# The X filter of a channel in four transfers instead of one, and a channel's x in one transfer instead of two

## The chip, the cores and the metric

The kernel runs on one core of a Trainium2 chip. The metric is the time of one execution on the device in microseconds, lower is better. It is given as the median of three runs.

## The reference

The input x has 4 images of 64 channels of 256 x 256 float32. Two small networks make a filter each for rows and columns (hx and hy, 256 taps by 64 channels), and each channel of each image is convolved causally with the outer product of its two filters, by way of an FFT in the reference. A bias times x is added.

```python
hx = _implicit_filter(z, Xw1, Xb1, Xw2, Xb2, Xw3, Xb3, Xwo, Xfreq, t, deltas)   # sin layers, times a decay
hy = _implicit_filter(z, Yw1, Yb1, Yw2, Yb2, Yw3, Yb3, Ywo, Yfreq, t, deltas)
k = jnp.einsum('ijk,imk->ijmk', hx, hy)[0]
k = jnp.transpose(k, (2, 0, 1))
fft_size = 2 * L
k_f = jnp.fft.rfft2(k, s=(fft_size, fft_size)) / fft_size
u_f = jnp.fft.rfft2(x.astype(jnp.float32), s=(fft_size, fft_size))
y = jnp.fft.irfft2(u_f * k_f, s=(fft_size, fft_size))[..., :L, :L]
out = y + x * bias[:, None, None]
```

## The kernel before

The convolution is separable, so it is done as two products with Toeplitz matrices of the filters, channel by channel (64 channels). The kernel first computes the filters on TensorE, VectorE and ScalarE and stores them, reversed and with zeros behind, into a DRAM tensor of 384 values a row (grev, in the trace filters_reversed). A Toeplitz tile is then a load whose rows overlap: partition p reads 256 values from position p on.

Per channel there are two filter tiles in t_stage, of 128 partitions by 256 values each (128 KB). The Y filter (load_t_y, L164) has 128 shifted rows. The X filter (load_t_x, L160) has 32 shifted rows, and the same 32 for each of the four images, since stage 1 works in four row groups of 32 partitions, one for an image. It is one DMA, whose source has the dimensions [0, 4], [1, 32], [1, 256] (step, size).

x is loaded for stage 1 as x_raw (8 blocks of 32 rows by 256 columns of each image, 1 MB a channel, in two DMAs of 512 KB, one for each half of the blocks; load_x, L144), and once more, turned, as x_side for the bias term (two DMAs of 512 KB, load_side). The output leaves in two DMAs of 512 KB (store_y). x_raw, t_stage, x_side and y_out are buffered for four channels (TURN).

ScalarE rounds the filter tiles and the first three blocks of x to a reduced float32 (t_hi at L331, x_hi at L337), copies a slice of the filter (t_raw, L332), and, once stage 1 is done, z to z_hi (L343, four copies). VectorE makes the remainders t_lo (L406), x_lo (L412) and z_lo (L419, four), and finishes the output with the bias term (L431, four). TensorE runs stage 1 of channel c + 1 (L257, psz) and then stage 2 of channel c (L295 to L297, psy). Stage 1 waits until z_lo of the channel before it has been made, as psz is single.

Each engine's program is in order and written out: per channel ScalarE does split_t(c + 2), split_x(c + 2), then the four z_hi copies of channel c + 1; VectorE the same splits, split_z of c + 1 and finish_y of c. All DMAs are issued on SP's queue. In its loop (L203 to L218) SP waits for stage 1 and the splits of channel c, issues the filters and x of channel c + 4 into the freed buffers, and then, twice, waits for half of the output of channel c, stores it and issues the x_side of channel c + 4. Each DMA adds 16 to its semaphore when it is complete.

In the start SP issues the x of the first two channels, stores the filters, issues the two X filters and the two Y filters of channels 0 and 1 (L188 to L192), and then the rest of the first four channels.

Of the kernel before, what the change touches and what calls it, by code (L numbers as in the profile page):

```python
# [13 lines left out]
P = 128  # L14
# [14 lines left out]
TILE = 32  # L29
SUBS = 8  # L30
# [4 lines left out]
TURN = 4  # L35
# [15 lines left out]
def build_program(nc, x, xt, networks, bias, decay, out, E, ORDER, S):  # L51
# [3 lines left out]
    GROW = S + P  # L55
    IMAGES = P // TILE
    assert S == SUBS * TILE and IMAGES == 4

    grev = nc.dram_tensor("filters_reversed", (P, GROW), F32, kind="Internal").ap()

    with ExitStack() as ctx:
        def sb(name, shape, dt=F32):
            return ctx.enter_context(nc.sbuf_tensor(name, shape, dt))

        def sem(name):
            return ctx.enter_context(nc.semaphore(name))
# [20 lines left out]
        x_raw = sb("x_raw", [P, TURN, SUBS, S])  # L87
# [9 lines left out]
        t_stage = sb("t_stage", [P, TURN, 2, S])  # L97
# [19 lines left out]
        x_landed = [sem(f"x_landed{c}") for c in range(TURN)]  # L117
        side_landed = [sem(f"side_landed{q}") for q in range(PAIRS)]
        t_landed = [sem(f"t_landed{c}") for c in range(TURN)]
        t_first_landed = sem("t_first_landed")  # L120
# [20 lines left out]

        @block.sync
        def _(sp):
            def load_x(i, q):  # L144

                c, half = q // 2, slice(q % 2 * SUBS // 2, (q % 2 + 1) * SUBS // 2)
                src = x[bass.ds(TURN * i + c, 1), q % 2, :, :].rearrange("o p e -> p (o e)")
                sp.dma_start(x_raw[:, c, half, :].rearrange("p u j -> p (u j)"), src).then_inc(x_landed[c], 16)  # L148

            def load_side(i, q):  # L150
                src = xt[bass.ds(TURN * i + q // 2, 1), q % 2, :, :].rearrange("o p e -> p (o e)")
                dst = x_side[:, q, :, :, :].rearrange("p h a r -> p (h a r)")
                sp.dma_start(dst, src).then_inc(side_landed[q], 16)  # L153

            def store_y(i, q):
                channel = TURN * i + q // 2
                dst = out[bass.ds(channel, 1), q % 2, :, :].rearrange("o p e -> p (o e)")
                sp.dma_start(dst, y_out[:, q, :, :, :].rearrange("p a k j -> p (a k j)")).then_inc(y_stored[q], 16)  # L158

            def load_t_x(i, c, landed):  # L160
                src = bass.AP(grev.tensor, (TURN * i + c) * GROW, [[0, IMAGES], [1, TILE], [1, S]])
                sp.dma_start(t_stage[:, c, 0, :], src).then_inc(landed, 16)  # L162

            def load_t_y(i, c):  # L164
                src = bass.AP(grev.tensor, (C + TURN * i + c) * GROW, [[1, P], [1, S]])
                sp.dma_start(t_stage[:, c, 1, :], src).then_inc(t_landed[c], 16)  # L166

            def store_rows(f):
                for g, part in enumerate(halves):
                    dst = bass.AP(grev.tensor, f * C * GROW + g * H, [[GROW, C], [1, H]])  # L170
                    sp.dma_start(dst, grow[part, f, :]).then_inc(rows_stored[f], 16)

            for f in range(2):
                sp.dma_start(nets[:, f, :], networks[f, :, :]).then_inc(nets_landed[f], 16)
            sp.dma_start(decay_sb[:, :, :].rearrange("p f k -> p (f k)"), decay).then_inc(tables_landed, 16)
            sp.wait_ge(idle_ready, 1)
            dst = bass.AP(grev.tensor, S, [[GROW, P], [1, P]])
            sp.dma_start(dst, idle[:, 0:2 * P].bitcast(F32)).then_inc(zeros_stored, 16)
            sp.dma_start(bias_bc[:, :], bias.partition_broadcast(P)).then_inc(bias_landed, 16)
            for q in range(4):  # L180
                load_x(0, q)
            sp.wait_ge(rows_ready[0], 1)
            store_rows(0)
            sp.wait_ge(rows_ready[1], 1)
            store_rows(1)
            sp.wait_ge(zeros_stored, 16)
            sp.wait_ge(rows_stored[0], 32)
            load_t_x(0, 0, t_first_landed)  # L188
            load_t_x(0, 1, t_landed[1])
            sp.wait_ge(rows_stored[1], 32)  # L190
            load_t_y(0, 0)
            load_t_y(0, 1)  # L192
            for c in range(2, TURN):
                load_x(0, 2 * c)
                load_side(0, 2 * c - 4)
                load_x(0, 2 * c + 1)
                load_side(0, 2 * c - 3)
                load_t_x(0, c, t_landed[c])
                load_t_y(0, c)
            for q in range(PAIRS - 4, PAIRS):  # L200
                load_side(0, q)

            def iteration(i, last):  # L203
                for c in range(TURN):
                    if not last:

                        sp.wait_ge(t_split, TURN * i + c + 1)
                        sp.wait_ge(z_product, TURN * i + c + 1)
                        sp.wait_ge(t_raw_done, TURN * i + c + 1)
                        load_t_x(i + 1, c, t_landed[c])  # L210
                        load_t_y(i + 1, c)
                        load_x(i + 1, 2 * c)
                        load_x(i + 1, 2 * c + 1)
                    for q in (2 * c, 2 * c + 1):
                        sp.wait_ge(y_done, 2 * PAIRS * i + 2 * q + 6)  # L215
                        store_y(i, q)
                        if not last:
                            load_side(i + 1, q)  # L218

            with sp.Fori(0, ITERS - 1) as i:  # L220
                iteration(i, False)
            iteration(ITERS - 1, True)
            for q in range(PAIRS):
                sp.wait_ge(y_stored[q], 16 * (ITERS + 1))
# [95 lines left out]
        @block.scalar  # L320
        def _(act):
            for l in range(LAYERS):
                for f in range(2):
                    act.wait_ge(mlp_reduced[f], l + 1)
                    nc.scalar.activation(hidden[:, f, :], reduced[:, f, :], ACT.Sin,
                                         scale=2.0 * PI_INSIDE).then_inc(mlp_sine[f], 1)

            def split_t(i, c):
                k = c % TURN
                act.wait_ge(t_landed[k], 32 * (i + c // TURN) + (32 if k else 16))  # L330
                nc.scalar.copy(t_hi[:, k, :, :], t_stage[:, k, :, :]).then_inc(t_hi_done, 1)  # L331
                nc.scalar.copy(t_raw[:, k, :], t_stage[:, k, 0, SPLIT * TILE:S]).then_inc(t_raw_done, 1)  # L332

            def split_x(i, c):
                k = c % TURN
                act.wait_ge(x_landed[k], 32 * (i + c // TURN + 1))
                nc.scalar.copy(x_hi[:, c % 2, :, :], x_raw[:, k, 0:SPLIT, :]).then_inc(x_hi_done, 1)  # L337

            def evacuate(i, c, bank):
                act.wait_ge(z_product, TURN * i + c + 1)  # L340
                for q in range(2):
                    for a in range(2):
                        nc.scalar.copy(z_hi[:, c % 2, q, :, a, :], bank[:, q, a, :, :]).then_inc(z_hi_done, 1)  # L343

            split_x(0, 0)
            split_x(0, 1)
            act.wait_ge(t_first_landed, 16)
            nc.scalar.copy(t_hi[:, 0, 0, :], t_stage[:, 0, 0, :]).then_inc(first_hi, 1)
            nc.scalar.copy(t_raw[:, 0, :], t_stage[:, 0, 0, SPLIT * TILE:S]).then_inc(t_raw_done, 1)
            act.wait_ge(t_landed[0], 16)  # L350
            nc.scalar.copy(t_hi[:, 0, 1, :], t_stage[:, 0, 1, :]).then_inc(t_hi_done, 1)
            split_t(0, 1)
            evacuate(0, 0, psy)

            def iteration(i, last):
                for c in range(TURN):
                    if not last or c + 2 < TURN:
                        split_t(i, c + 2)
                        split_x(i, c + 2)
                    if not last or c + 1 < TURN:  # L360
                        evacuate(i, c + 1, psz)

            with act.Fori(0, ITERS - 1) as i:
                iteration(i, False)
            iteration(ITERS - 1, True)
# [145 lines left out]
```

## Time and profile before

| | us |
|---|---|
| median of 3 runs | 653.37 |
| lowest and highest of them | 649.6, 654.28 |
| the profiled execution | 653.89 |
| its span, first to last instruction | 652.1 |

The groups below come from one profiled execution. Times are microseconds from the start of the span unless marked ns. PE is TensorE's matmuls and PEld its weight loads (beside the matmuls), DVE is VectorE, ACT ScalarE, SP SyncE and SPq its queue with the DMA issues. L and a number is a line of the kernel. A busy PE is not PE at its peak, since matmuls are pipelined.

### The profile page before, as it was taken

Reading aid. Unit: us, or ns where it says so; the run is one execution under the profiler, and the core shown is the slowest. Engines: PE = TensorE matmul, PEld = TensorE weight load, DVE = VectorE, ACT = ScalarE, POOL = GpSimd, SP = SyncE. Lnnn points to the kernel's source line nnn. Section 1 sums busy time; section 2 is a strip of 40 time slices with the busy share of each in tenths; the row PEclk is TensorE's granted clock in tenths of the full one; section 3 lists DMA queues with packets and bytes.
Section 4 is the critical chain, followed back from the end, with each engine's and each line's share of the span. In section 5 each row is a group of like instructions: output and inputs, shape, how many; then the busy total and the mean of one; then the engine's idle time right before and its main releaser. Section 6 shows DMA issues by size and latency. Waiting matters only on the chain.

```text
span 652.1 us, 25989 instructions
## 1 busy us (share of the span) xinstructions
PE 590.8 (91%) x10951; PEld 508.2 (78%) x10951; DVE 435.4 (67%) x670; ACT 235.6 (36%) x456; POOL 0.2 (0%) x4
## 2 busy tenths in 40 slices
PE   8699999999989889999989999989989889989887
PEld 2598888877877878877877877877877778878775
DVE  5258776676676676676676676676675766776775
ACT  2234434234234234234334334334334234334231
POOL 0000000000000000000000000000000000000000
PEclk9789999999999999999999999999999999999999
DMA  5899999999999999999999999999999999999974
GB/s 171 248 344 367 356 347 344 326 367 338 347 352 350 347 354 338 350 368 351 347 358 352 331 366 344 336 358 343 338 343 321 354 332 352 367 340 356 354 286 195
DMA packets 74014, 219.10 MB, mean 336 GB/s; under 512 B 7696, under 2 KB 24848, under 8 KB 74000
## 3 DMA queue, kind: packets, MB, share of 16 engines
q1 hardware_dynamic: 74000, 218.89, 95.2%
q8 instruction: 11, 0.18, 0.1%
q14 instruction: 3, 0.02, 0.0%
HBM read 151.56 MB, written 67.31 MB: 336 GB/s over the span
## 4 chain that ended last, share of the span: by engine, by line
SPq 75%; issue 10%; PE 9%; DMA 3%; DVE 2%; ACT 0%; DVEq 0%
SPq L166 23%; SPq L148 18%; SPq L158 14%; SPq L153 13%; SPq L162 6%; PE psz L257 4%; DMA x_raw<-x_dram 2%; PE psy L257 1%; DVE z_lo L419 1%; PE psy L230 1%; PE psy L295 1%; PE psy L296 1%; PE psy L297 1%; DMA t_stage<-filters_reversed 1%; SPq L215 1%
## 5 line engine op out<-in xcount | busy, mean ns | idle before, releaser
L431 DVE SCALAR_TENSOR_TENSOR y_out<-x_side,bias_bc,psy 128x512 f32<-128x512 f32 x256 | 174.0, 744 | 1.1 <-PE psy L297 1.0
L419 DVE TENSOR_TENSOR z_lo<-psz,z_hi 128x512 fp32r<-128x512 f32 x252 | 156.2, 683 | 20.5 <-ACT z_hi L343 20.5
L295 PE MATMUL psy<-z_hi,t_hi 128*128 128x512 f32 x384 | 156.9, 409 | 0.3 <-DVE y_out L431 0.3
L257 PE MATMUL psz<-t_raw,x_raw 32*128 32x32 f32 (+4 forms) x5040 | 155.2, 273 | 0.2 <-issue 0.2
L257 PEld LDWEIGHTS psz<-t_raw,x_raw 32*128 32x128 f32 x5040 | 153.6, 188 | 0.4 <-issue 0.4
L296 PE MATMUL psy<-z_hi,t_lo 128*128 128x512 f32 x384 | 150.3, 391 | 0.0
L297 PE MATMUL psy<-z_lo,t_hi 128*128 128x512 f32 x384 | 149.7, 390 | 0.0
L257 PE MATMUL psz<-t_hi,x_hi 32*128 32x256 f32 x1512 | 96.0, 288 | 52.1 <-DVE z_lo L419 52.1
L412 DVE TENSOR_TENSOR x_lo<-x_raw,x_hi 128x768 fp32r<-128x768 f32 x64 | 61.2, 958 | 121.5 <-ACT x_hi L337 121.5
L343 ACT CAST z_hi<-psz 128x512 fp32r<-128x512 f32 x252 | 128.8, 597 | 35.7 <-PE psz L257 35.7
L257 PEld LDWEIGHTS psz<-t_hi,x_hi 32*128 32x128 f32 x1512 | 75.1, 187 | 77.7 <-DVE z_lo L419 71.3
L331 ACT CAST t_hi<-t_stage 128x512 fp32r<-128x512 f32 x63 | 39.1, 621 | 243.8 <-DMA t_stage<-filters_reversed 243.8
L337 ACT CAST x_hi<-x_raw 128x768 fp32r<-128x768 f32 x64 | 53.4, 835 | 104.8 <-DMA x_raw<-x_dram 104.8
L257 PE MATMUL psz<-t_hi,x_lo 32*128 32x256 f32 x1512 | 89.0, 274 | 0.0
L295 PEld LDWEIGHTS psy<-z_hi,t_hi 128*128 128x128 f32 x384 | 72.0, 187 | 16.8 <-issue 0.7
L297 PEld LDWEIGHTS psy<-z_lo,t_hi 128*128 128x128 f32 x384 | 72.1, 188 | 15.8
L296 PEld LDWEIGHTS psy<-z_hi,t_lo 128*128 128x128 f32 x384 | 72.2, 188 | 12.9
L406 DVE TENSOR_TENSOR t_lo<-t_stage,t_hi 128x512 fp32r<-128x512 f32 x63 | 43.6, 692 | 53.5 <-ACT t_hi L331 53.5
L257 PEld LDWEIGHTS psz<-t_hi,x_lo 32*128 32x128 f32 x1512 | 75.5, 188 | 0.0
L257 PE MATMUL psz<-t_lo,x_hi 32*128 32x256 f32 x1512 | 54.3, 274 | 0.0
L257 PEld LDWEIGHTS psz<-t_lo,x_hi 32*128 32x128 f32 x1512 | 49.1, 188 | 0.0
L332 ACT COPY t_raw<-t_stage 128x160 f32<-128x160 f32 x63 | 20.3, 322 | 0.0
(34 smaller groups left out, 60.9 us busy)
## 6 DMA issues: line engine op xcount, KB each, us to landing
x_raw<-x_dram SPq DMA_DIRECT2D x128, 512.0 KB, 8.1
x_side<-x_turned_dram SPq DMA_DIRECT2D x128, 512.0 KB, 11.9
out_dram<-y_out SPq DMA_DIRECT2D x128, 512.0 KB, 11.4
t_stage<-filters_reversed SPq DMA_DIRECT2D x128, 128.0 KB
nets<-networks SPq DMA_DIRECT2D x2, 194.0 KB, 2.5
decay_sb<-decay SPq DMA_DIRECT2D x1, 128.0 KB, 2.9
filters_reversed<-grow SPq DMA_DIRECT2D x4, 32.0 KB, 1.9
filters_reversed<-idle SPq DMA_DIRECT2D x1, 64.0 KB, 2.7
```

What stands on the lines that cost most here:

```text
L148: sp.dma_start(x_raw[:, c, half, :].rearrange("p u j -> p (u j)"), src).then_inc(x_landed[c], 16)
L153: sp.dma_start(dst, src).then_inc(side_landed[q], 16)
L158: sp.dma_start(dst, y_out[:, q, :, :, :].rearrange("p a k j -> p (a k j)")).then_inc(y_stored[q], 16)
L166: sp.dma_start(t_stage[:, c, 1, :], src).then_inc(t_landed[c], 16)
L257: mm = pe.matmul(bank[:, g // 2, g % 2, jc, 0:n], x_part[rows, u, jc * P:jc * P + P], t_part[rows, at + TILE * u:S + at], start=start, sto ...
L295: pe.matmul(ps, hi, z_hi[:, s, q, h, :, :], start=start, stop=False)
L296: pe.matmul(ps, lo, z_hi[:, s, q, h, :, :], start=False, stop=False)
L297: return pe.matmul(ps, hi, z_lo[:, s, q, h, :, :], start=False, stop=stop)
L343: nc.scalar.copy(z_hi[:, c % 2, q, :, a, :], bank[:, q, a, :, :]).then_inc(z_hi_done, 1)
L412: nc.vector.tensor_tensor(x_lo[:, s, :, :], x_raw[:, k, 0:SPLIT, :], x_hi[:, s, :, :].bitcast(F32), ALU.subtract).then_inc(x_split, 1)
L419: nc.vector.tensor_tensor(z_lo[:, c % 2, q, :, a, :], bank[:, q, a, :, :], z_hi[:, c % 2, q, :, a, :].bitcast(F32), ALU.subtract).then_inc ...
L431: nc.vector.scalar_tensor_tensor(out=y_out[:, q, h, :, :], in0=x_side[:, q, h, :, :], scalar=scale, in1=psy[:, s, h, :, :], op0=ALU.mult, ...
```

## The change

The X filter's DMA is split by image: four DMAs, each of 32 partitions, whose source has the dimensions [1, 32], [1, 256]. The semaphore counts that ScalarE waits for follow: five DMAs a channel add 80 instead of 32, and the first X filter adds 64.

The x of a channel comes in one DMA of 1 MB, 8 KB for each partition, and x is laid out in DRAM by the host so that a partition's 8 KB are contiguous. ScalarE waits for 16 instead of 32. In the start and in the loop one issue of x stands where two did.

```diff
-            def load_x(i, q):
-
-                c, half = q // 2, slice(q % 2 * SUBS // 2, (q % 2 + 1) * SUBS // 2)
-                src = x[bass.ds(TURN * i + c, 1), q % 2, :, :].rearrange("o p e -> p (o e)")
-                sp.dma_start(x_raw[:, c, half, :].rearrange("p u j -> p (u j)"), src).then_inc(x_landed[c], 16)
+            def load_x(i, c):
+                src = x[bass.ds(TURN * i + c, 1), :, :].rearrange("o p e -> p (o e)")
+                sp.dma_start(x_raw[:, c, :, :].rearrange("p u j -> p (u j)"), src).then_inc(x_landed[c], 16)
...
             def load_t_x(i, c, landed):
-                src = bass.AP(grev.tensor, (TURN * i + c) * GROW, [[0, IMAGES], [1, TILE], [1, S]])
-                sp.dma_start(t_stage[:, c, 0, :], src).then_inc(landed, 16)
+
+                src = bass.AP(grev.tensor, (TURN * i + c) * GROW, [[1, TILE], [1, S]])
+                for g in range(IMAGES):
+                    sp.dma_start(t_stage[TILE * g:TILE * g + TILE, c, 0, :], src).then_inc(landed, 16)
...
-            for q in range(4):
-                load_x(0, q)
+            load_x(0, 0)
+            load_x(0, 1)
...
             for c in range(2, TURN):
-                load_x(0, 2 * c)
+                load_x(0, c)
                 load_side(0, 2 * c - 4)
-                load_x(0, 2 * c + 1)
                 load_side(0, 2 * c - 3)
...
                         load_t_x(i + 1, c, t_landed[c])
                         load_t_y(i + 1, c)
-                        load_x(i + 1, 2 * c)
-                        load_x(i + 1, 2 * c + 1)
+                        load_x(i + 1, c)
...
-                act.wait_ge(t_landed[k], 32 * (i + c // TURN) + (32 if k else 16))
+                act.wait_ge(t_landed[k], 80 * (i + c // TURN) + (80 if k else 16))
...
-                act.wait_ge(x_landed[k], 32 * (i + c // TURN + 1))
+                act.wait_ge(x_landed[k], 16 * (i + c // TURN + 1))
...
-            act.wait_ge(t_first_landed, 16)
+            act.wait_ge(t_first_landed, 16 * IMAGES)
...
-    x_pieces = x.reshape(images, channels, 2, SUBS // 2, TILE, seq).transpose(1, 2, 0, 4, 3, 5)
+    x_pieces = x.reshape(images, channels, SUBS, TILE, seq).transpose(1, 0, 3, 2, 4)
...
-        given("x_dram", x_pieces.reshape(channels, 2, P, SUBS // 2 * seq)),
+        given("x_dram", x_pieces.reshape(channels, P, SUBS * seq)),
```

## Rows read from the trace of the kernel before

**Rows 1.** The page, chain that ended last: shares of the span by engine.

```profile
SPq 75%; issue 10%; PE 9%; DMA 3%; DVE 2%; ACT 0%; DVEq 0%
```

**Rows 2.** Waits: engine, line, releaser: total us, times, longest; last row SP's own.

```profile
ACT t_hi L331 <- DMA t_stage<-filters_reversed: 243.8, 59, 5.1
...
ACT x_hi L337 <- DMA x_raw<-x_dram: 104.8, 59, 2.3
...
PE psz L257 <- DVE z_lo L419: 52.1, 54, 3.2
...
SPq L158 <- DVE y_out L431: 32.8, 14, 8.0
```

**Rows 3.** Timeline of ScalarE: start, us, instruction, count [idle before, releaser].

```profile
24.30 0.62 ACT L331 CAST t_hi<-t_stage 128x512 fp32r<-128x512 f32 x1 [1.11 <-DMA t_stage<-filters_reversed]
...
29.01 2.05 ACT L343 CAST z_hi<-psy 128x512 fp32r<-128x512 f32 x4 [3.86 <-PE psy L257]
...
39.54 2.06 ACT L343 CAST z_hi<-psz 128x512 fp32r<-128x512 f32 x4 [5.35 <-PE psz L257]
...
65.98 2.06 ACT L343 CAST z_hi<-psz 128x512 fp32r<-128x512 f32 x4 [4.77 <-PE psz L257]
...
101.23 2.06 ACT L343 CAST z_hi<-psz 128x512 fp32r<-128x512 f32 x4 [0.27 <-PE psz L257]
...
630.29 2.04 ACT L343 CAST z_hi<-psz 128x512 fp32r<-128x512 f32 x4
```

**Rows 4.** Windows of one channel: us, busy us of five engines, PEclk, DMA share, GB/s.

```profile
57.17:65.98 8.81, 8.81 (x171) 7.75 (x172) 6.59 (x10) 3.63 (x8) 0.00 (x0) 1.00 1.03 388
65.98:74.79 8.81, 8.81 (x171) 7.75 (x172) 6.58 (x10) 3.63 (x7) 0.00 (x0) 1.00 1.01 373
```

**Rows 5.** Timeline of all engines, one channel in mid-run.

```profile
304.75 0.50 PE L295 MATMUL psy<-z_hi,t_hi 128*128 128x512 f32 x1
...
305.73 0.83 ACT L337 CAST x_hi<-x_raw 128x768 fp32r<-128x768 f32 x1 [2.01 <-DMA x_raw<-x_dram]
...
310.00 0.39 PE L257 MATMUL psz<-t_hi,x_hi 32*128 32x256 f32 x4 [0.88 <-DVE z_lo L419]
```

**Rows 6.** Windows of single microseconds in the same channel.

```profile
303.00:304.00 1.00, 1.00 (x44) 1.00 (x40) 0.47 (x1) 0.72 (x2) 0.00 (x0) 1.00 1.05 418
304.00:305.00 1.00, 1.00 (x36) 0.96 (x30) 0.22 (x1) 0.00 (x0) 0.00 (x0) 1.00 0.79 307
305.00:306.00 1.00, 1.00 (x5) 0.80 (x5) 0.00 (x0) 0.27 (x1) 0.00 (x0) 1.00 0.87 236
```

**Rows 7.** The page, DMA packets, and issues: count, KB each, us to landing.

```profile
DMA packets 74014, 219.10 MB, mean 336 GB/s; under 512 B 7696, under 2 KB 24848, under 8 KB 74000
...
x_raw<-x_dram SPq DMA_DIRECT2D x128, 512.0 KB, 8.1
...
t_stage<-filters_reversed SPq DMA_DIRECT2D x128, 128.0 KB
...
bias_bc<-bias_dram SPq DMA_DIRECT2D x1, 32.0 KB, 5.6
```

**Rows 8.** The issues by tile: duration in ns min/median/max, first and last start.

```profile
L162 SPq DMA_DIRECT2D t_stage<-filters_reversed x64: 547/591/712, 16.4 to 613.4; - x64
L166 SPq DMA_DIRECT2D t_stage<-filters_reversed x64: 336/2540/3485, 17.7 to 614.2; - x64
...
L148 SPq DMA_DIRECT2D x_raw<-x_dram x128: 383/888/1765, 3.1 to 618.4; - x128
```

**Rows 9.** Timeline of SP's queue, one early channel.

```profile
46.69 0.59 SPq L162 DMA_DIRECT2D t_stage<-filters_reversed  x1
47.49 0.34 SPq L166 DMA_DIRECT2D t_stage<-filters_reversed  x1
48.03 2.05 SPq L148 DMA_DIRECT2D x_raw<-x_dram  x2
52.95 0.36 SPq L158 DMA_DIRECT2D out_dram<-y_out  x1
```

## The prediction

> **What bounds the kernel now.** I read the page first, then the waits, then the timeline of ScalarE and of one channel, then the transfers. On the page three quarters of the chain that ended last lie in SP's queue [rows 1]: the last thing waited for is mostly a DMA issue. The waits say where this is felt. ScalarE stood 243.8 us in front of L331 for the filters of a channel (t_stage), 104.8 us in front of L337 for x, and TensorE 52.1 us at the start of stage 1 for VectorE's z_lo; SP itself waited for compute only 32.8 us [rows 2].
>
> The timeline of ScalarE gives two speeds. Its first z_hi copy (L343) of a channel marks each channel once. Channel 1 comes at 39.54, channel 4 at 65.98, channel 8 at 101.23, and up to there each wait ends on PE: 8.81 us a channel [rows 3]. In such a period PE is busy for all of it [rows 4]. Channel 62 comes at 630.29 [rows 3]. So the 61 intervals from channel 1 to 62 took 590.75 us, 9.68 on average, and the last 54 of them (630.29 - 101.23) / 54 = 9.80. The first eight channels live on loads that were issued ahead (a load is allowed four channels before stage 1 needs it); then the loads fall behind, and the kernel runs at the pace of the transfers.
>
> How a late load reaches PE is seen in one channel [rows 5]. PE ends stage 1 and begins stage 2 at 304.75, so z could be copied then. But ScalarE is in order, and the x_hi copy ahead of the z_hi copies waits 2.01 us for x, starts at 305.73 and takes 0.83; the z_hi copies follow it at about 306.5 instead of 304.8, and PE's next stage 1 starts at 310.00 after 0.88 us idle. The difference of the two periods, about 1 us, is this.
>
> **Why the transfers take 9.8 us a channel.** A channel moves six transfers of 512 KB (x, x_side and y, two each) and two of 128 KB (t_stage), 3.41 MB. At 418 GB/s, the rate of a good microsecond, that is 8.2 us, less than 8.81; but two microseconds later it is 307, then 236 [rows 6]. The packets say why. The page lists 512 transfers of the loop (three kinds of 128 and the 128 of t_stage) and 9 of the start, 521. It has 7,696 packets under 512 B; 128 of them are the bias's (32 KB over 128 partitions is 256 B each). The other 7,568 fit one small completion packet from each engine that a transfer uses: 521 x 16 = 8,336, and 8,336 - 7,568 = 768 = 64 x 12 [rows 7]. So 64 transfers run on 4 engines instead of 16, and the only kind of the loop of which there are 64 alike in form is the X filter's (L162), whose source begins with the dimension of step 0 and size 4. I infer that; no row names an engine.
>
> Four engines then carry, per channel, (3.41 - 0.131) / 16 + 0.131 / 4 = 0.238 MB, and twelve carry 0.205. An engine at the good rate moves 418 / 16 = 26.1 GB/s: 9.1 us for the four, 7.8 for the twelve. Measured are 9.80, so 1.08 of the sum. The low microseconds are those in which the twelve wait for the queues of the four. The DMA share stays at 0.79 and 0.87 in them, where the rate falls to 236 of 418 [rows 6], which I read as packets stretched by waiting. That the issue of t_y (L166), which can take 0.34 us, takes 2.54 in the median fits a full queue [rows 8].
>
> **The change, part by part.**
> *X filter in four transfers.* The source now begins with a dimension of 32, as the destination does. If each of the four uses 16 engines, every engine gets 8 packets of 1 KB instead of 32 on four engines. The four heavy engines fall from 0.238 to 3.41 / 16 = 0.213 MB: 8.2 us at the good rate, and with the factor 1.08 of above 8.8. Small packets may go worse when all engines carry them at once: if the 0.262 MB of t_stage went at 236 GB/s, the worst row, they would take 1.11 us, and with 3.146 MB at 418 (7.53) that is 8.6; with 1.08 on top 9.3. Ends: 8.2 and 9.3 (which gives 39.54 + 61 x 9.3, 30 us over PE's pace, less the lead below: about 624); I take 8.8, the factor that the kernel itself shows. That is level with PE's 8.81, so the bound passes to PE. A lag of 0.1 us a channel would be hidden besides: the present kernel lagged by 9.80 - 8.81 = 1 us a channel for seven channels before it lost time, so the lead is worth about 7 us.
>
> No row shows a transfer of 32 partitions on its own. The Trainium skill (DMA: Bandwidth & Descriptors, section on why a DMA increments its semaphore by 16) states that the hardware path uses the largest number up to 16 that divides the slowest dimensions of both sides: 4 before and 16 after; this trace agrees for the before side by its 64 x 12 missing small packets.
>
> *Issue on SP.* L162 costs 0.59 us in nearly every issue (547 to 712 ns) [rows 8]. Four instead of one: between 3 x 0.34 = 1.0 (the cheapest filter issue) and 3 x 0.59 = 1.8 us more a channel; I take 1.8. What covers it: in a PE-bound channel SP issues t_x at 46.69, t_y, and both x by 48.03 + 2.05 = 50.08, and then waits for y until 52.95 [rows 9], 2.9 us of nothing. Behind the four issues stand t_y, x, then the stores of y. If the cover were gone, the 1.8 less the x issue saved (below) would be paid in full, 1.4 a channel. In the start eight issues instead of two stand ahead of t_y(0) and t_y(1), 6 x 0.59 = 3.5 us; the second channel's filters, now split at 24.30, are needed when PE is done with its first stage 1, at 29.01 [rows 3], so this costs nothing. The last part of the first X filter is issued 1.8 us later, but no engine has 32 packets of it any more; from 0 to 1.8 us, I take 0.
>
> *x in one transfer of 1 MB.* One issue less, 0.38 us at its cheapest, 0.89 in the median [rows 8]. The bytes are the same, and ScalarE waited for both halves before as well, so nothing starts later or earlier. I take zero; the issue saved lies in SP's slack once SP isn't behind, and is worth 0.4 to 0.9 us a channel where it is.
>
> *Completion waits.* The constants 80 and 16 stand for the same data. One more small packet or two per engine and channel; nothing to price.
>
> **The sum.** Channel 1 stays at 39.54, the 61 intervals go from 590.75 to 61 x 8.81 = 537.4, the end after channel 62 stays: 53.3 us less. The profiled execution took 653.9 us (652.1 of it the span; the median of the runs is 653.4, 0.1% less). 653.9 - 53.3 = 600.6, about 601. Less is hardly possible, since PE has no gap left; the startup may give or take 2 us, and the PE gap at the last channel is kept.
>
> **The rivals.**
> *A: the transfers remain the bound at another limit, shared by all 16 engines.* The kernel would need 3.41 MB in 8.81 us, 387 GB/s for 550 us. Periods of 8.81 us show 388 and 373 GB/s [rows 4], single microseconds up to 418 [rows 6], so the rate is reached but nowhere held. If 373 is the ceiling, a channel takes 9.15 us: 61 x 9.15 = 558, that is 621; the lead takes up to 7 us off, 614 to 621. If the ceiling is lower, 360, it is 9.47 us and 641. For it: only one period shows 388. Against: those periods still carried the uneven load.
> The Trainium skill (DMA: Bandwidth & Descriptors, section Bandwidth) puts HBM's share of a core at about 358 GB/s, by which a channel would take 9.5 us and the kernel about 644. The 388 and 418 of the rows are above it.
> *B: nothing changes.* The count of packets means something else, the 32-partition transfers use few engines too, or all 16 engines are truly full, as the shares near 1 say at face value: 654. Against it the rates of 236 and 307 at such shares.
> *C: slower, SP's issue is the bound.* If the time in SP's queue is the issuing itself and not waiting for room, then 1.8 - 0.4 = 1.4 us a channel is added to a full queue: 653.9 + 61 x 1.4 = 739. For it: the chain's 75%. Against: t_y's issue costs 0.34 us at its cheapest and 2.54 in the median, x's 0.38 and 0.89 [rows 8], so most of that time is waiting. It decides from the point where SP's issues together pass 8.81 us. At their cheap prices they are now 0.59 + 0.34 for the filters and six at about x's 0.38, 3.2 in all; after the change 4.6, and gaps as the 0.2 us between the end of t_x at 47.28 and t_y at 47.49 [rows 9] make it 6.6.
> The Trainium skill (DMA: Bandwidth & Descriptors, section Rules for kernel authors) speaks against the change's form: transfers to disjoint parts of the partitions serialize, so one of 128 partitions should be used. By it alone the four would bring nothing and cost three issues, 1.8 us a channel where SP is the bound and nothing where it isn't; no row here has such a pair.
>
> **How the numbers follow.** Forecast (PE-bound or nearly, 596 to 612) 0.66; A, with the dear small packets (612 to 645), 0.19; B 0.08; C 0.07. Predicted time 601. The range that leaves out 2 in 10 takes the startup's few us below, 596, and most of A above, up to 632, the middle between A's 621 and 641. Forecast and A are faster by over 1%: 0.85. B is within 1% (about what runs that spread over 649.6 to 654.3 can tell from no change): 0.08. C is slower: 0.07.
>
> **What the profile after would show.** The packets under 512 B rise to 128 + 16 x (521 + 192 - 64) = 10,512: each transfer on 16 engines. The waits of ScalarE for t_stage and x go from 349 us to under 60, and its z_hi copies wait for PE in nearly every channel; channel 62's first copy is near 577; the 52 us of PE's waiting for z_lo are almost gone; the microseconds of 236 GB/s vanish and the mean rate is near 365. SP waits for y most of the time. Wrong would be: fewer than 8,000 small packets, with the 256 filter transfers on four engines each (B), waits of ScalarE on DMA that stay with 16 even engines (A), or SP's issues back to back with short landings (C).

## The result and the profile after

The changed kernel takes 595.8 us in the median (595.27 to 597.41) where the kernel before takes 653.8 in the same comparison: a ratio of 0.913, 95% interval 0.908 to 0.917. Forecast were 601 us, with a range of 596 to 632. The median lies at the range's lower end, 0.2 us under the 596 written; the profiled execution took 597.4.

In the changed kernel each line number from 148 on is two lower than in the kernel before: L329 are the t_hi copies, L335 those of x_hi, L341 those of z_hi, L255 stage 1, L417 z_lo. From the page: the busy line of the engines, the DMA packets, the chain by engine and the new rows among the DMA issues.

```profile
PE 582.3 (98%) x10950; PEld 504.8 (85%) x10951; DVE 432.0 (73%) x670; ACT 241.9 (41%) x456; POOL 0.2 (0%) x4
...
DMA packets 68639, 219.11 MB, mean 368 GB/s; under 512 B 10513, under 2 KB 27665, under 8 KB 60433
...
PE 94%; DVE 2%; DMA 1%; SPq 1%; issue 1%; ACT 0%; DVEq 0%
...
x_raw<-x_dram SPq DMA_DIRECT2D x64, 1024.0 KB, 12.3
...
t_stage<-filters_reversed SPq DMA_DIRECT2D x256, 32.0 KB, 6.9
```

The chain that ended last was SP's queue for 75% [rows 1]; now it is PE for 94%. The small packets are 10,513 against 7,696 [rows 7]: 128 of the bias, 16 for each of 649 transfers, which is 10,512, and one of another queue. So each 32-partition transfer uses 16 engines.

ScalarE's timeline gives the pace, read as in [rows 3]: channels 1, 4 and 62.

```profile
34.10 2.05 ACT L341 CAST z_hi<-psz 128x512 fp32r<-128x512 f32 x4 [1.13 <-PE psz L255]
...
62.43 2.06 ACT L341 CAST z_hi<-psz 128x512 fp32r<-128x512 f32 x4 [4.00 <-PE psz L255]
...
573.64 2.06 ACT L341 CAST z_hi<-psz 128x512 fp32r<-128x512 f32 x4 [3.44 <-PE psz L255]
```

From channel 4 to 62 it takes (573.64 - 62.43) / 58 = 8.81 us a channel, PE's own pace, where the kernel before took (630.29 - 65.98) / 58 = 9.73. The intervals from channel 1 to 62 went from 590.75 to 539.54 us: 51.2 of the 56.9 us by which the span is shorter. Another 5.4 lie ahead of channel 1 and 0.3 behind channel 62. Windows of 100 us show PE without a gap and the transfers at an even rate (columns as in [rows 4]).

```profile
100.00:200.00 100.00, 100.00 (x1919) 87.76 (x1921) 75.77 (x116) 42.06 (x80) 0.00 (x0) 1.00 1.01 387
300.00:400.00 100.00, 100.00 (x1898) 87.84 (x1895) 74.99 (x114) 43.18 (x81) 0.00 (x0) 1.00 1.02 388
```

The waits, with the counterparts of [rows 2]:

```profile
ACT z_hi L341 <- PE psz L255: 183.3, 63, 6.8
...
ACT x_hi L335 <- DMA x_raw<-x_dram: 102.6, 61, 2.1
ACT t_hi L329 <- DMA t_stage<-filters_reversed: 39.3, 48, 4.7
...
PE psz L255 <- DVE z_lo L417: 3.2, 1, 3.2
...
SPq L156 <- DVE y_out L429: 175.2, 121, 7.1
```

ScalarE's wait for the filters fell from 243.8 to 39.3 us and PE's for z_lo from 52.1 to 3.2. ScalarE's wait for x stayed, 102.6 against 104.8. That wait costs nothing now: in all 63 channels ScalarE waits for PE again before the z_hi copies.

### The profile page after: what moved, and what is told of

The parts are those of the page before. It is cut to its first block, busy times and chain, and to the rows that moved or that the text cites. A ratio compares the mean times of both kernels' runs of the same rounds, so it can differ in the third digit from the quotient of the medians.

```text
span 595.2 us, 26236 instructions
## 1 busy us (share of the span) xinstructions
PE 582.3 (98%) x10950; PEld 504.8 (85%) x10951; DVE 432.0 (73%) x670; ACT 241.9 (41%) x456; POOL 0.2 (0%) x4
## 2 busy tenths in 40 slices
DMA packets 68639, 219.11 MB, mean 368 GB/s; under 512 B 10513, under 2 KB 27665, under 8 KB 60433
## 4 chain that ended last, share of the span: by engine, by line
PE 94%; DVE 2%; DMA 1%; SPq 1%; issue 1%; ACT 0%; DVEq 0%
PE psz L255 48%; PE psy L293 17%; PE psy L294 15%; PE psy L295 15%; DMA t_stage<-filters_reversed 1%; DVE z_lo L417 1%; SPq L162 1%; PE psy L228 1%; DVE y_out L429 0%; DMA filters_reversed<-grow 0%; DVE turns L383 0%; DVE rest L389 0%; DVE whole L386 0%; ACT z_hi L341 0%; PE psz L242 0%
## 5 line engine op out<-in xcount | busy, mean ns | idle before, releaser
L417 DVE TENSOR_TENSOR z_lo<-psz,z_hi 128x512 fp32r<-128x512 f32 x252 | 156.5, 684 | 137.5 <-ACT z_hi L341 137.5
L341 ACT CAST z_hi<-psz 128x512 fp32r<-128x512 f32 x252 | 129.5, 601 | 183.3 <-PE psz L255 183.3
L255 PE MATMUL psz<-t_raw,x_raw 32*128 32x32 f32 (+4 forms) x5040 | 154.5, 273 | 0.9 <-issue 0.9
L255 PEld LDWEIGHTS psz<-t_raw,x_raw 32*128 32x128 f32 x5040 | 153.1, 188 | 1.0 <-issue 1.0
L255 PE MATMUL psz<-t_hi,x_hi 32*128 32x256 f32 x1512 | 94.6, 286 | 3.2 <-DVE z_lo L417 3.2
L335 ACT CAST x_hi<-x_raw 128x768 fp32r<-128x768 f32 x64 | 53.4, 835 | 102.6 <-DMA x_raw<-x_dram 102.6
L255 PEld LDWEIGHTS psz<-t_hi,x_hi 32*128 32x128 f32 x1512 | 73.0, 185 | 25.2 <-issue 21.9
L255 PE MATMUL psz<-t_hi,x_lo 32*128 32x256 f32 x1512 | 87.6, 271 | 0.0
L255 PEld LDWEIGHTS psz<-t_hi,x_lo 32*128 32x128 f32 x1512 | 73.1, 186 | 0.0
L329 ACT CAST t_hi<-t_stage 128x512 fp32r<-128x512 f32 x63 | 39.3, 623 | 40.4 <-DMA t_stage<-filters_reversed 39.3
L255 PE MATMUL psz<-t_lo,x_hi 32*128 32x256 f32 x1512 | 53.7, 274 | 0.0
L255 PEld LDWEIGHTS psz<-t_lo,x_hi 32*128 32x128 f32 x1512 | 48.5, 188 | 0.0
## 6 DMA issues: line engine op xcount, KB each, us to landing
x_side<-x_turned_dram SPq DMA_DIRECT2D x128, 512.0 KB, 11.8
```

The source lines that it names most:

```text
L255: mm = pe.matmul(bank[:, g // 2, g % 2, jc, 0:n], x_part[rows, u, jc * P:jc * P + P], t_part[rows, at + TILE * u:S + at], start=start, sto ...
L417: nc.vector.tensor_tensor(z_lo[:, c % 2, q, :, a, :], bank[:, q, a, :, :], z_hi[:, c % 2, q, :, a, :].bitcast(F32), ALU.subtract).then_inc ...
```

## The experiments

The pace below is always that from channel 4 to channel 62, read from the first z_hi copy of each in the run's own profile. Ratios are to the kernel before in the same comparison. Each diff shows the lines that make the difference; semaphore counts and the host's layout of x, where they follow from these, are left out.

### Which part of the change it is

The X filter's split alone, on the kernel before:

```diff
-                src = bass.AP(grev.tensor, (TURN * i + c) * GROW, [[0, IMAGES], [1, TILE], [1, S]])
-                sp.dma_start(t_stage[:, c, 0, :], src).then_inc(landed, 16)
+                src = bass.AP(grev.tensor, (TURN * i + c) * GROW, [[1, TILE], [1, S]])
+                for g in range(IMAGES):
+                    sp.dma_start(t_stage[TILE * g:TILE * g + TILE, c, 0, :], src).then_inc(landed, 16)
```

> The kernel before with the X filter in four transfers of 32 partitions; x stays in two transfers of 512 KB. Theory (uneven engines): this is the whole gain, 595 to 599 us, 10,513 + 64 x 16 = 11,537 packets under 512 B. Rival (the 1 MB transfer of x and its shorter issue are what helps): 625 to 654 us.

Measured: 596.2 us, ratio 0.914 (0.909 to 0.918), pace 8.81, and 11,536 small packets. This is the whole gain. In the less-compute runs below, where PE does not hide it, x in one transfer adds a little more. The other half, x in one transfer with the filter's transfer left on 4 engines, is the changed kernel with the lines above turned back:

> The changed kernel with the X filter put back into one transfer whose source begins with a step of 0 and a size of 4; x stays in one transfer of 1 MB. Theory: the four heavy engines keep their load, so the time stays at 648 to 656 us and the pace at about 9.8 us a channel. Rival (x's transfer helps): 600 to 640 us.

Measured: 709.3 us, ratio 1.085 (1.079 to 1.091), pace 10.80. Neither of the two was right: x's transfer neither leaves the time as it is nor helps; beside the filter's transfer on 4 engines it costs 57 us. The small packets are 6,672, which is 128 + 16 x 393 + 4 x 64, so the X filter is on 4 engines as before, and the engines' bytes are those of the kernel before. The uneven load alone does not fix the pace, then. More on this below.

### Engines or transfers

The X filter in two transfers of 64 partitions:

```diff
-                src = bass.AP(grev.tensor, (TURN * i + c) * GROW, [[1, TILE], [1, S]])
-                for g in range(IMAGES):
-                    sp.dma_start(t_stage[TILE * g:TILE * g + TILE, c, 0, :], src).then_inc(landed, 16)
+                src = bass.AP(grev.tensor, (TURN * i + c) * GROW, [[0, 2], [1, TILE], [1, S]])
+                for g in range(2):
+                    sp.dma_start(t_stage[2 * TILE * g:2 * TILE * (g + 1), c, 0, :], src).then_inc(landed, 16)
```

> The changed kernel with the X filter in two transfers of 64 partitions, each with a source that begins with a step of 0 and a size of 2. Theory (the number of engines follows the first dimension): each runs on 2 engines, which then carry 3.277 / 16 + 0.131 / 2 = 0.270 MB a channel, at 26.1 GB/s 10.4 us, with the factor 1.08 of the kernel before 11.2 us: about 34 + 61 x 11.2 + 22 = 739 us, or 720 to 750, slower than before. Small packets: 128 + 16 x (9 + 64 x 6) + 2 x 128 = 6,672. Rival (a smaller transfer or fewer repeats of a row are what helps): between 596 and 654 us.

Measured: 856.1 us, ratio 1.311 (1.300 to 1.322), with the 6,672 small packets that were expected. The sign and the count are right, the size is not: the pace is (833.33 - 76.78) / 58 = 13.04 us, not 11.2. This run shows the mechanism most plainly. Windows, then SP's timeline of the same stretch:

```profile
298.00:299.00 1.00, 1.00 (x6) 0.82 (x5) 0.22 (x1) 0.00 (x0) 0.00 (x0) 1.00 1.01 414
299.00:300.00 1.00, 1.00 (x6) 0.79 (x6) 0.00 (x0) 0.61 (x1) 0.00 (x0) 1.00 0.54 221
300.00:301.00 1.00, 1.00 (x6) 0.84 (x5) 0.74 (x1) 1.00 (x3) 0.00 (x0) 1.00 0.13 53
301.00:302.00 1.00, 0.94 (x5) 0.44 (x3) 1.00 (x3) 1.00 (x3) 0.00 (x0) 1.00 0.18 71
```

```profile
296.95 4.24 SPq L166 DMA_DIRECT2D t_stage<-filters_reversed  x1
301.38 0.33 SPq L146 DMA_DIRECT2D x_raw<-x_dram  x1
```

In the third microsecond the DMA share is 0.13, and 0.13 x 16 = 2.1 engines, moving 53 GB/s, 26 each. Two engines work and fourteen have nothing, while SP stands 4.24 us in one issue of the Y filter, a transfer for all 16. When that is through, x follows at 301.38. The share is 1.08 in the next microsecond, but at 147 GB/s; only from 305 us on is the rate above 300 GB/s again (329). No row shows why it takes so long to come back.

One transfer of 128 partitions without a repeated dimension takes the number of engines and the number of transfers apart:

```diff
-                src = bass.AP(grev.tensor, (TURN * i + c) * GROW, [[1, TILE], [1, S]])
-                for g in range(IMAGES):
-                    sp.dma_start(t_stage[TILE * g:TILE * g + TILE, c, 0, :], src).then_inc(landed, 16)
+                src = bass.AP(grev.tensor, (TURN * i + c) * GROW, [[1, P], [1, S]])
+                sp.dma_start(t_stage[:, c, 0, :], src).then_inc(landed, 16)
```

> The changed kernel with the X filter loaded by one transfer of 128 partitions without repeats (128 shifted rows, as the Y filter has), which leaves the X filter of images 1 to 3 wrong. It takes apart the number of engines from the number of transfers. Theory: 16 engines in one transfer do as well as four transfers, 594 to 598 us. Rival (four small transfers matter in themselves): 620 to 654 us.

Measured: 597.3 us, ratio 0.915 (0.909 to 0.921), pace 8.81. This kernel leaves out the repetition: images 1 to 3 get other rows of the filter, and their result is wrong; the bytes moved are as many. One transfer on 16 engines gives the same time as four; the four are only the way to name the right bytes without the dimension of step 0 in front. PE sets the pace in both, so the time does not say which form moves faster; ScalarE's wait for the filters is 11.8 us with the one and 39.3 with the four.

### How near the transfers are to the bound

Less compute beside all the transfers, on the kernel before, on the changed kernel, and on the kernel before with the split alone (stage 1 loses its two products with remainders, stage 2 its middle product, and VectorE makes 8 columns of t_lo and x_lo):

```diff
-                        for_images(bank, jc, u, lo, t_hi[:, k, 0, :], 0, False, False)
...
-                        for_images(bank, jc, u, hi, t_lo[:, k, 0, :], 0, False, False)
...
-                    pe.matmul(ps, lo, z_hi[:, s, q, h, :, :], start=False, stop=False)
```

> The kernel before with less compute and all its transfers: TensorE leaves out the products with t_lo and x_lo (the middle product of stage 2, and two thirds of the hi part of stage 1), and VectorE makes only 8 columns of t_lo and x_lo. The result is less exact. Theory (transfers are the bound, four heavy engines): the time stays, 640 to 656 us, the pace 9.7 to 9.8 us a channel from the first channels on. Rival (compute, or its mesh with late loads, sets the pace): under 620 us.

> The changed kernel with the same part of the compute left out. It shows the pace that the 16 even engines can hold. Theory (compute was the bound at 8.81 us, transfers close under it): 8.3 to 8.7 us a channel, 565 to 588 us. Rival 1 (transfers were already the bound at 8.81): 594 to 597 us. Rival 2 (transfers had much room): under 560 us.

> The X filter in four transfers, x in two of 512 KB, and the same part of the compute left out. Beside the run before it shows what the one transfer of x is worth where transfers are the bound. Theory: nothing, within 3 us of it. Rival (8 KB a partition moves faster than 4 KB, or one issue less matters): 5 to 25 us slower than it.

Measured: 648.2 us (ratio 0.991, 0.987 to 0.996) with a pace of 9.84; 574.7 us with 8.49; 583.9 us with 8.69. The first two came as the theory had them, but for a pace a little over 9.8 in the first. The third missed: it was expected within 3 us of the second, and it is 9 us slower, as the rival had it. Windows of the first and of the second of them:

```profile
100.00:200.00 100.00, 79.32 (x1161) 69.17 (x1160) 54.67 (x101) 37.15 (x72) 0.00 (x0) 0.80 0.97 345
```

```profile
100.00:200.00 100.00, 83.83 (x1368) 72.78 (x1368) 65.40 (x120) 43.47 (x84) 0.00 (x0) 0.89 1.03 414
```

PE has 7,495 matmuls instead of some 10,950. Its busy time falls by less, from 590.8 to 519.3 us in the first and from 582.3 to 468.1 us in the second, as the granted clock is lower, 0.80 and 0.89 in these windows. Still PE is idle for about a fifth of each run (80% and 82% busy), and the kernel before hardly moves: its transfers set the pace, at 345 GB/s. With even engines the same bytes go at 414 GB/s for 100 us, and at 398 to 401 in the three hundreds that follow. So in the changed kernel the transfers have at least (8.81 - 8.49) / 8.81 = 4% of room. At least, since the second run is not all transfers: its SP still waits 85.0 us for y. The third run is 9 us slower than the second, and differs from it by x alone: one transfer of 1 MB does a little better where the engines are even and PE is not the bound. Whether by its packets of 8 KB or by the issue saved, these runs do not separate. In the full kernel PE hides it (596.2 against 595.8 us).

### SP's slack

Eight transfers of 16 partitions for the X filter:

```diff
-                for g in range(IMAGES):
-                    sp.dma_start(t_stage[TILE * g:TILE * g + TILE, c, 0, :], src).then_inc(landed, 16)
+                for g in range(2 * IMAGES):
+                    src = bass.AP(grev.tensor, (TURN * i + c) * GROW + 16 * (g % 2), [[1, 16], [1, S]])
+                    sp.dma_start(t_stage[16 * g:16 * g + 16, c, 0, :], src).then_inc(landed, 16)
```

> The changed kernel with the X filter in eight transfers of 16 partitions: 14 issues a channel instead of 10, about 4 x 0.42 = 1.7 us more of SP's queue, which waits for y 2.3 us a channel in the changed kernel, and 64 more small packets a channel. Theory (SP has slack, compute is the bound): 595 to 600 us. Rival (SP's issues are close to the bound): 1 us or more a channel, over 620 us.

Measured: 635.4 us, ratio 0.973 (0.965 to 0.981), pace (611.40 - 66.25) / 58 = 9.40. The theory missed, and the time is the rival's, over 620; the loss of 0.59 us a channel is smaller than the rival's 1 us. It has 14,608 small packets, 16 for each transfer, so its engines are even. SP's timeline of one channel of it, and of the changed kernel:

```profile
307.32 4.48 SPq L162 DMA_DIRECT2D t_stage<-filters_reversed  x8
312.00 0.35 SPq L166 DMA_DIRECT2D t_stage<-filters_reversed  x1
312.54 0.35 SPq L146 DMA_DIRECT2D x_raw<-x_dram  x1
313.16 0.36 SPq L156 DMA_DIRECT2D out_dram<-y_out  x1
...
316.28 4.71 SPq L162 DMA_DIRECT2D t_stage<-filters_reversed  x8
```

```profile
299.23 2.36 SPq L162 DMA_DIRECT2D t_stage<-filters_reversed  x4
301.78 0.35 SPq L166 DMA_DIRECT2D t_stage<-filters_reversed  x1
302.32 0.35 SPq L146 DMA_DIRECT2D x_raw<-x_dram  x1
305.01 0.35 SPq L156 DMA_DIRECT2D out_dram<-y_out  x1
```

Between x and the first store of y the changed kernel's SP waits 305.01 - 302.67 = 2.3 us. With eight transfers that wait is gone (312.89 to 313.16). SP's whole turn takes 316.28 - 307.32 = 8.96 us without a wait for y, more than PE's 8.81. The eight cost 4.48 us, 0.56 each, where I had put 0.42; four more of them use up the 2.3 us. The 0.42 was the duration of an issue without the time between two: the eight here last 0.36 us in the median and 1.07 at the most, and the rest lies between them. How much of it is waiting for room wasn't taken apart. The issues of the changed kernel are hidden, but four more are not.

### Why x in one transfer costs 57 us beside uneven engines

x in one transfer, the X filter on 4 engines, and the 8 KB of a partition in two rows of 4 KB, and in four of 2 KB (the diff shows two):

```diff
-                src = x[bass.ds(TURN * i + c, 1), :, :].rearrange("o p e -> p (o e)")
-                sp.dma_start(x_raw[:, c, :, :].rearrange("p u j -> p (u j)"), src).then_inc(x_landed[c], 16)
+                src = x[bass.ds(TURN * i + c, 1), :, :, :].rearrange("o h p e -> p (o h) e")
+                sp.dma_start(x_raw[:, c, :, :].rearrange("p (h u) j -> p h (u j)", h=2), src).then_inc(x_landed[c], 16)
```

> The X filter in one transfer on 4 engines, x in one transfer of 1 MB, but each partition's 8 KB lie as two rows of 4 KB in DRAM, as in the kernel before. With x in 8 KB rows the time was 709 us where the kernel before has 652. Theory (the large packets are what hurts beside the uneven load): back at 645 to 660 us, 128 x 64 packets of 8 KB gone. Rival (one transfer instead of two hurts, whatever its packets): 700 to 715 us.

> The same with four rows of 2 KB for each partition: 32,768 packets of 2 KB for x. If the size of the packets of x sets how far the light engines run dry, the time is at or under that with 4 KB rows, 625 to 655 us; if small packets cost more than that gives back, 655 to 690 us; if only the number of transfers counts, 700 to 715 us.

Measured: 686.6 us (ratio 1.050, 1.045 to 1.055), pace 10.31; and 685.3 us (1.048, 1.043 to 1.053), pace 10.30. The first expectation missed on both sides. Of the second's three ranges the middle one, 655 to 690 us, holds the time, but not for its reason: rows of 2 KB cost nothing beside rows of 4 KB. The packet size accounts for some 23 of the 57 us, and the rest stays with the one transfer whatever its rows. The other direction, x in four transfers of 256 KB on the kernel before:

```diff
-                c, half = q // 2, slice(q % 2 * SUBS // 2, (q % 2 + 1) * SUBS // 2)
-                src = x[bass.ds(TURN * i + c, 1), q % 2, :, :].rearrange("o p e -> p (o e)")
-                sp.dma_start(x_raw[:, c, half, :].rearrange("p u j -> p (u j)"), src).then_inc(x_landed[c], 16)
+                c = q // 2
+                for h in (q % 2 * 2, q % 2 * 2 + 1):
+                    src = x[bass.ds(TURN * i + c, 1), h, :, :].rearrange("o p e -> p (o e)")
+                    dst = x_raw[:, c, 2 * h:2 * h + 2, :].rearrange("p u j -> p (u j)")
+                    sp.dma_start(dst, src).then_inc(x_landed[c], 16)
```

> The kernel before with x in four transfers of 256 KB (2 KB rows) instead of two of 512 KB; the X filter stays on 4 engines. The queue seems to hand a transfer to the engines one after the other, so that a full queue of a heavy engine holds back what the light ones could take; the larger a transfer's share for one engine, the longer. One transfer of 1 MB took 685 to 709 us, two of 512 KB 655. Theory (share per engine counts): faster than the kernel before, 630 to 648 us. Rival (the issues or the small packets cost as much as that gives, or two transfers were special): 650 to 675 us.

Measured: 641.9 us, ratio 0.981 (0.976 to 0.985), pace 9.56, within the theory's bounds. It is a small gain, clear of 1 but not clearly as much as 2%. The order is 10.3 us a channel with one transfer, 9.73 with two, 9.56 with four, at the same bytes on the same engines: the smaller the piece of x that is issued at once, the less the uneven load costs. That fits a queue that serves the engines in turn within a transfer and stands still at the first full one; but this inside of the queue is argued from these paces, and no row shows it.

### An order of the start

The filters of channels 2 and 3 ahead of their x and x_side:

```diff
             for c in range(2, TURN):
+                load_t_x(0, c, t_landed[c])
+                load_t_y(0, c)
                 load_x(0, c)
                 load_side(0, 2 * c - 4)
                 load_side(0, 2 * c - 3)
-                load_t_x(0, c, t_landed[c])
-                load_t_y(0, c)
```

> The changed kernel with the filters of channels 2 and 3 issued in the start ahead of the x and x_side of those channels. ScalarE waited 4.7 us for the filter of channel 2 at 31.4 and 3.0 us for that of channel 3. If that wait is on the path, 1 to 4 us faster than the changed kernel's 596 us; if TensorE's wait there is only for z_lo of the first channel, no difference, within 1 us.

Measured: 597.5 us (596.7 to 597.8), ratio 0.914 (0.910 to 0.917): not distinguishable from the changed kernel, so ScalarE's wait in the start was not on the path. No exact version among the runs beats the changed kernel. The 574.7 us of the less-compute kernel leave out products with remainders and are not a version of it.

## Why the prediction was right, and where it wasn't

**What bounds the kernel before.** Held, and shown: with less compute it keeps its time (9.84 us a channel, with PE idle for a fifth of the time).

**The four engines.** The inference from 64 x 12 missing small packets held: the counts of all runs follow the rule of 16, 4 or 2 completion packets for each transfer, and the share of 0.13 in the run with two engines is the direct sight of it. The Trainium skill's rule on how many engines a transfer uses (DMA: Bandwidth & Descriptors, section on why a DMA increments its semaphore by 16) was borne out for 32, 16 and 64 partitions as well.

**The pace after.** I put the transfers at 8.8, level with PE's 8.81. Measured is 8.49 with less compute. The term that was mis-sized is the factor 1.08 over the sum of bytes at 418 GB/s: with even engines it is 8.49 / 8.2 = 1.04. The factor is no property of the engines; it held the idle of the queue. It was 1.08 before, 10.80 / 9.1 = 1.19 with x in one transfer, and 13.04 / 10.4 = 1.25 with two engines. Small packets on all engines at once didn't get dear, which was the upper end, 9.3. The forecast's own figures left 0.01 us a channel between the transfers and PE, so that the bound passed to PE with 4% or more to spare is in part luck.

**PE as the next bound.** Right: 8.81 us from channel 4 on, the 61 intervals 539.5 us against 537.4 in the sum.

**The start.** It was put at nothing, give or take 2 us, and channel 1 came 5.4 us earlier, which more than makes up for the 2.1 us that the intervals stayed behind the forecast's 53.3. About 1 us of the 5.4 is the change's. From the first issue of an X filter to ScalarE's first copy of it, the kernel before took 20.85 - 16.38 = 4.47 us and the changed one 17.87 - 14.47 = 3.40; the other runs with that filter's transfer on 4 engines took 4.15 to 4.39 us, those with four transfers, or one on 16 engines, 3.35 to 3.55. Another 1.9 us lie ahead of this issue and are scatter: its start lies anywhere between 14.2 and 16.5 us in the runs of either form. The last 2.5 us are nearly all TensorE's granted clock. After 3.02 us of waiting for that copy (1.93 in the changed kernel) PE ran the first two stages 1 of the kernel before at a mean of 0.58 and 0.60, partly at the lower level of 1.2 GHz, in 7.54 and 7.22 us; the changed kernel had 0.73 and 0.72, and took 6.2 us for each. What gave the one profiled execution more of the higher level than the other, the runs don't show. In the changed kernel's profile channel 4 gave 1.9 us back (10.70 us for 8.81), with PE waiting for nothing that the profile shows.

**SP's issues.** Hidden, as said, and the four cost 2.1 to 2.4 us together against 0.59, near the 1.8 more that was put. The cover is thinner than it looked: rival C's point lies at fewer than four more issues.

**x in one transfer.** "Nothing starts later or earlier" and "zero" hold for the change as a whole, where PE covers it, and fail as a statement on its own: beside the uneven engines it costs 57 us. The step that failed is the pricing by bytes and issue cost alone; what it left out is how long one transfer holds the queue.

**Signs named.** Right were the packets (10,512 forecast), the end of the microseconds at 236 GB/s (the lowest of the nine from 300 us on is 342), the mean rate (365 forecast, 368 measured) and channel 62 near 577 (573.6). Wrong was that ScalarE's waits on DMA fall under 60 us: they are 141.9, since x lands behind its filters in each channel, needed then or not. SP waits for y in 121 stores, but for 175 us, 29% of the span and not most of it.

**The rivals.** A is refuted up to 414 GB/s for 100 us, which is also above the share of about 358 GB/s that the Trainium skill gives a core (DMA: Bandwidth & Descriptors, section Bandwidth). By that section both cores of a pair at work get this share; here one core ran. The Trainium skill's advice against several transfers to parts of the partitions (DMA: Bandwidth & Descriptors, section Rules for kernel authors) speaks of transfers that use all engines either way, and the runs agree with it there: one transfer on 16 engines took 597.3 us, four 595.8. B fell by the packets. C did not occur at four transfers; at eight its mechanism did, for 0.59 us a channel.

## What to carry to other kernels

Count the small completion packets of a profile against 16 for each transfer: what is missing are transfers on few engines, and a source that begins with a short repeated dimension is the first suspect. Split such a load along that dimension, as long as SP has room for the issues, and expect more than the bytes say, since the few engines hold the others up, as the run with two engines shows (share 0.13). A DMA share near 1 does not say that the engines are evenly used or that they are the bound: it was 1.01 to 1.02 with 4% of room, and 0.97 at 345 GB/s beside uneven engines.

## What the hardware showed that was not expected

A transfer on few engines holds back those that come behind it: with the X filter on two engines, thirteen or fourteen of the sixteen had nothing for about two microseconds of a channel (shares 0.13 and 0.18, 53 and 71 GB/s), in the first of them while SP stood in the issue of a transfer meant for all. And beside uneven engines the form of x sets the pace: 10.80 us a channel with one transfer of 8 KB rows, 10.31 with one of 4 KB rows, 9.73 with two transfers and 9.56 with four. With even engines and less compute the one transfer is the faster form, 8.49 against 8.69 with two.
